# Block-diagonal causal self-attention: scores by sequence in 128x64 column tiles, the mask added by VectorE

## The chip, the cores and the metric

The kernel runs on one core of a Trainium2 chip. The time is that of the device for one execution, in microseconds (us), and the median of several executions is compared. The engines are called PE (TensorE, matrix products), DVE (VectorE), ACT (ScalarE), POOL (GpSimd) and SP (SyncE, which issues the DMAs). Each works through its own queue in order, and they wait for each other on semaphores.

## What is computed

The program is a perceiver of two layers on x, 8 sequences of 64 tokens of width 256 (512 tokens in all). In each layer a cross-attention, a self-attention and a gated or expert feed-forward block are added to x. The change touches the first self-attention, 16 heads of width 128. The reference of that block:

```python
def _L0_attn_ref(x, W_K, W_Q, W_V, W_O):
    k = jnp.einsum('ihd,bpd->biph', W_K, x)
    q = jnp.einsum('ihd,bpd->biph', W_Q, x)
    v = jnp.einsum('ihd,bpd->biph', W_V, x)
    scores = jnp.einsum('biph,biqh->biqp', k, q)
    mask = jnp.tril(jnp.ones((pos, pos), dtype=x.dtype))
    masked = scores * mask - jnp.float32(10000000000.0) * (1.0 - mask)
    attn = jax.nn.softmax(masked / jnp.sqrt(jnp.float32(d_head)), axis=-1)
    z = jnp.einsum('biqp,biph->biqh', attn, v)
    z_flat = jnp.transpose(z, (0, 2, 1, 3)).reshape(b, pos, -1)
    return jnp.einsum('df,bqf->bqd', W_O, z_flat)
...
x = x + _L0_attn_ref(_layernorm(x, axis=-1), L0_attn_W_K, L0_attn_W_Q, L0_attn_W_V, L0_attn_W_O)
```

A token attends only to earlier tokens of its own sequence, so of the 512x512 scores of a head only eight diagonal blocks of 64x64 count.

## The kernel before

All stages stand one after another in one program, each engine with its own written-out order. The 512 tokens are four tiles (`TT = 4`) of 128 partitions, so each tile holds two sequences. In the first self-attention (`l0_attn`, once for each engine) the 16 heads are taken in pairs `n`, `u` being the head in the pair; a loop of four passes with two pairs each makes eight pairs. The weights of a pair come in one DMA into `wa[k]`, two buffers in turn, and SP loads the pair after next once the output projection of a pair is done.

For one pair PE does, in this order: keys and queries of both heads, transposed (L800, eight matmuls of 512 columns into banks 0, 1, 3, 4); the scores (L808 and L811); values of token tiles 0 to 2 for both heads (L817); the turn of the first head's probabilities (L825, `transpose`); values of tile 3; the turn of the second head; the mix of values and probabilities (L839); the output projection (L846, banks 2 and 5). ACT copies keys out of PSUM into `kaT` (L1361), computes the exponentials with a bias from the row maximum and sums them by row in the same instruction (L1365), and copies the turned probabilities to `paT` (L1370). DVE copies queries to `qaT` (L1780), takes the row maximum (L1783) and scales it (L1784), inverts the sums (L1787), normalizes (L1789), copies the values to `va` (L1792), copies the mix to `zaT` (L1795) and adds the projection to x (L1811).

The scores of a head fill a bank of 512 columns: four 128x128 blocks, one for each token tile. The mask of such a block, 0 where query and key are in one sequence and the key isn't later, and -1e10 elsewhere, is first put into the bank by a bf16 matmul of an identity with the mask, and the products are accumulated on it:

```python
pe.matmul(bank[6 + u], ident_b[:], causal_b[:].unsqueeze(1).broadcast_to([P, TT, P]),
          start=True, stop=False, skip_group_check=True)
```

So half of each block is masked to zero probability, but is carried through the maximum, exponential, normalization, turn and copy. `chain(...)` on DVE increments a semaphore after an instruction and makes DVE wait for it, so that the next instruction may read what this one wrote. Every f32 matmul shows in the trace as two records, a transpose as one.

What sets the order around the change: the values of the first three tiles stand between scores and first turn, and the fourth between the two turns, so that PE has work during the softmax.

Of the kernel before, what the change touches and what calls it, by code (L numbers as in the profile page):

```python
# [31 lines left out]
P = 128  # L32
# [98 lines left out]
def build(nc, a, out, stages=(1, 2, 3, 4, 5, 6)):  # L131
    with ExitStack() as ctx:
# [138 lines left out]
        a_summed = sem("a_summed")  # L271
# [110 lines left out]
        ident_b = sb("ident_b", [P, P], BF16)  # L382
        causal_b = sb("causal_b", [P, P], BF16)
        masks_ready = sem("masks_ready")
# [252 lines left out]
        def _(pe):  # L637
# [151 lines left out]
            def l0_attn():  # L789
                pe.wait_ge(masks_ready, 1)  # L790
                with pe.Fori(0, HA // 4) as i:
                    for k in range(2):
# [11 lines left out]
                        for u in range(2):  # L804

                            pe.wait_ge(ka_ready, 2 * n + u + 1)
                            pe.wait_ge(qa_ready, 2 * n + u + 1)
                            pe.matmul(bank[6 + u], ident_b[:], causal_b[:].unsqueeze(1).broadcast_to([P, TT, P]),  # L808
                                      start=True, stop=False, skip_group_check=True)
                            for t in range(TT):  # L810
                                mm = pe.matmul(bank[6 + u][:, t * P:(t + 1) * P], qaT[:, u, t * P:(t + 1) * P],  # L811
                                               kaT[:, u, t * P:(t + 1) * P], start=False, stop=True, skip_group_check=True)
                            mm.then_inc(a_scored, 1)
# [8 lines left out]
                        def turn(u):  # L822
                            pe.wait_ge(a_normed, 2 * n + u + 1)
                            for t in range(TT):
                                mm = pe.transpose(bank[3 * u][:, t * P:(t + 1) * P], pa[:, u, t, :], ident)  # L825
# [443 lines left out]
        def _(act):  # L1269
# [85 lines left out]
            def l0_attn():  # L1355
                with act.Fori(0, HA // 4) as i:
                    for k in range(2):
# [4 lines left out]
                        for u in range(2):  # L1362
                            act.wait_ge(a_maxed, 2 * n + u + 1)
                            for t in range(TT):
                                e = act.activation(pa[:, u, t, :], bank[6 + u][:, t * P:(t + 1) * P], ACT.Exp, bias=maxa[:, u, t:t + 1],  # L1365
                                                   scale=HDA ** -0.5, accum_out=suma[:, u, t:t + 1])
                            e.then_inc(a_exped, 1)
                        for u in range(2):
                            act.wait_ge(a_turned, 2 * n + u + 1)
                            act.activation(paT[:, u, :, :].rearrange("p t q -> p (t q)"), bank[3 * u], ACT.Copy).then_inc(paT_ready, 1)  # L1370
# [175 lines left out]
        def _(pool):  # L1546
            def l0_xattn():

                pool.wait_ge(consts_loaded, 16)
# [64 lines left out]
        def _(v):  # L1614
# [40 lines left out]
            def begin():  # L1655
# [27 lines left out]
                v.tensor_copy(ident_b[:], ident)  # L1683
                v.tensor_copy(causal_b[:], const("causal")).then_inc(masks_ready, 1)
# [87 lines left out]
            def l0_attn():  # L1772
                PER_PAIR = 2
# [393 lines left out]
```

## Time and profile before

| what | us |
|---|---|
| median of 3 runs | 941.88 (941.0 to 943.59) |
| the profiled execution | 943.21 |
| its span, first to last instruction | 941.4 |
| PE busy | 885.4 (94% of the span) |
| PE weight loads busy | 591.3 (63%) |
| ACT busy | 445.7 (47%) |
| DVE busy | 395.7 (42%) |
| POOL busy | 34.3 (4%) |

The profile is that of one execution. PE's busy time holds the drain of each matmul, so neighbouring records overlap, and a busy PE isn't PE at its peak. Weight loads overlap matmuls. The chain of work that ended last is by 80% PE's, and the lines of the first self-attention stand in it with 6% (L800), 3% (L817) and 3% (L846). That stage runs from about 163 to 317 us of the span.

### The profile page before, as it was taken

The numbers are of one execution on the slowest core, as the hardware profiler recorded it, in microseconds if no ns is written. First come the engines' busy times: TensorE is split into PE (matmuls) and PEld (weight loads), VectorE is DVE, ScalarE is ACT, GpSimd is POOL, SyncE is SP. The second block draws the span as 40 slices with busy tenths as digits, with TensorE's granted clock in tenths as the row PEclk, the third lists the DMA queues.
The fourth block names the chain that finished last, engine by engine and source line by source line (L and its number), as shares of the span: only waits on it lengthen the run. The fifth ranks groups of instructions, "written<-read, shape, count | busy, mean of one in ns | idle before, by whom it ended". The sixth has DMA issues, their size and how long they took to land.

```text
span 941.4 us, 27833 instructions
## 1 busy us (share of the span) xinstructions
PE 885.4 (94%) x11562; PEld 591.3 (63%) x11562; DVE 395.7 (42%) x877; ACT 445.7 (47%) x826; POOL 34.3 (4%) x56
## 2 busy tenths in 40 slices
PE   6999996999999899999999999999999997679998
PEld 4788885677766545566666566666666565465555
DVE  3666665345444543323233232323232231565444
ACT  2777772223222333655566555665656555252111
POOL 0111110000000000000000000000000000300000
PEclk9999997999999899999999999999999999699999
DMA  4333332111116100234332433324332424001221
GB/s 131 63 63 63 63 66 87 39 51 45 45 69 193 34 0 1 48 63 80 61 64 61 75 76 53 75 58 81 68 60 58 75 36 111 1 1 42 93 67 40
DMA packets 57707, 57.80 MB, mean 61 GB/s; under 512 B 13716, under 2 KB 53652, under 8 KB 56468
## 3 DMA queue, kind: packets, MB, share of 16 engines
q1 hardware_dynamic: 57620, 56.49, 26.6%
q8 instruction: 73, 1.20, 0.5%
q14 instruction: 14, 0.11, 0.0%
HBM read 41.95 MB, written 0.52 MB: 45 GB/s over the span
## 4 chain that ended last, share of the span: by engine, by line
PE 80%; ACT 5%; DVE 5%; DMA 5%; issue 3%; SPq 2%; DVEq 0%
PE banks L1044 10%; PE banks L985 8%; PE banks L1012 7%; PE banks L1059 6%; PE banks L800 6%; PE banks L869 6%; DMA qaT<-r_heads 4%; ACT wa L1430 3%; PE banks L846 3%; PE banks L817 3%; PE banks L876 3%; PE banks L752 3%; PE banks L926 2%; PE banks L694 2%; PE banks L703 2%
## 5 line engine op out<-in xcount | busy, mean ns | idle before, releaser
L1430 ACT ACTIVATE wa<-banks 128x1024 f32<-128x1024 f32 x192 | 186.1, 1021 | 129.5 <-PE banks L1044 129.5
L1044 PE MATMUL banks<-q1bd,k1n 32*128 32x256 f32 (+1 forms) x1664 | 118.7, 399 | 9.2 <-ACT wa L1430 5.3
L1012 PE MATMUL banks<-w,big 128*32 128x256 f32 x1664 | 109.3, 381 | 0.0
L985 PE MATMUL banks<-big,w 128*32 128x384 f32 (+1 forms) x1024 | 102.5, 518 | 0.0
L1059 PE MATMUL banks<-wa,big 128*32 128x128 f32 x3072 | 101.5, 273 | 0.0
L1059 PEld LDWEIGHTS banks<-wa,big 128*32 128x32 f32 x3072 | 87.5, 110 | 15.3 <-issue 1.0
L1044 PEld LDWEIGHTS banks<-q1bd,k1n 32*128 32x128 f32 (+1 forms) x1664 | 73.8, 180 | 33.5 <-ACT wa L1430 12.9
L1012 PEld LDWEIGHTS banks<-w,big 128*32 128x32 f32 x1664 | 50.0, 110 | 58.3 <-issue 37.6
L1840 DVE COPY big<-banks 128x256 f32<-128x256 f32 x100 | 42.4, 424 | 100.6 <-PE banks L1012 99.8
L869 PE MATMUL banks<-xnT,ffn_w 128*128 128x512 f32 x136 | 61.0, 602 | 0.0
L800 PE MATMUL banks<-xnT,wa 128*128 128x512 f32 x128 | 58.6, 612 | 0.8 <-ACT xnT L1292 0.8
L985 PEld LDWEIGHTS banks<-big,w 128*32 128x32 f32 x1024 | 26.8, 109 | 50.7 <-issue 50.7
L1361 ACT ACTIVATE kaT<-banks 128x512 f32<-128x512 f32 x16 | 9.6, 597 | 87.5 <-PE banks L800 87.5
L1823 DVE COPY pa<-banks 128x384 f32<-128x384 f32 x32 | 17.8, 556 | 69.2 <-PE banks L985 69.1
L869 PEld LDWEIGHTS banks<-xnT,ffn_w 128*128 128x128 f32 x136 | 26.2, 194 | 29.8 <-issue 29.4
L800 PEld LDWEIGHTS banks<-xnT,wa 128*128 128x128 f32 x128 | 25.1, 197 | 29.7 <-issue 29.3
L1700 DVE TENSOR_REDUCE m_tile<-banks 128x8 f32<-128x1024 f32 x26 | 31.9, 1225 | 27.5 <-PE banks L722 27.5
L1823 DVE COPY paT<-banks 128x384 f32<-128x384 f32 (+1 forms) x30 | 18.6, 620 | 48.5 <-PE banks L985 48.4
L1336 ACT ACTIVATE probs0T<-banks 128x512 f32<-128x512 f32 x50 | 27.3, 595 | 19.4 <-PE banks L752 19.4
L1711 DVE TENSOR_TENSOR probs<-banks,m_new 128x512 f32<-128x512 f32 x52 | 33.5, 687 | 3.2
L1331 ACT ACTIVATE probs<-probs 128x512 f32<-128x512 f32 x50 | 30.6, 630 | 7.9 <-DVE probs L1711 7.9
L1780 DVE COPY qaT<-banks 128x512 f32<-128x512 f32 x16 | 11.1, 692 | 47.4 <-PE banks L800 47.4
(287 smaller groups left out, 1249.7 us busy)
## 6 DMA issues: line engine op xcount, KB each, us to landing
big<-in_ctxT SPq DMA_DIRECT2D x24, 384.0 KB, 4.7
qaT<-r_heads SPq DMA_DIRECT2D x96, 96.0 KB, 3.3
wa<-in_wa SPq DMA_DIRECT2D x8, 1024.0 KB, 4.9
ffn_w<-in_gu SPq DMA_DIRECT2D x17, 256.0 KB, 2.8
big<-in_ctxT SPq DMA_DIRECT2D x8, 512.0 KB, 4.7
qaT<-r_heads SPq DMA_DIRECT2D x28, 128.0 KB, 4.0
ctx_k<-in_ctxT SPq DMA_DIRECT2D x27, 128.0 KB, 2.0
ctx_v<-in_ctxT SPq DMA_DIRECT2D x26, 128.0 KB, 2.0
```

The source lines that it names most:

```text
L800: mm = pe.matmul(bank[3 * u + j], w[:, o:o + HDA], xnT[:, c, :], start=(c == 0), stop=(c == DC - 1))
L869: mm = pe.matmul(bank[2 * (k % 2) + j][0:width, :], wgu[k][:, c, j, 0:width], xnT[:, c, :], start=(c == 0), stop=(c == DC - 1))
L985: mm = pe.matmul(key_bank(n, m)[own, 0:w], w1[:, 1, c, m * P + q * QR:m * P + (q + 1) * QR], ctxc[j][:, :, c, :], start=(c == 0), stop=(c ...
L1012: mm = pe.matmul(value_bank(b, t)[own], ctxc[j][:, t - CHUNK[j], c, own], w1[:, 2, c, :], start=(c == 0), stop=(c == DC - 1), skip_group_c ...
L1044: mm = pe.matmul(bank[4 + q][0:keys, m * 256:(m + 1) * 256], k1n[j % 2][own, m, o:o + keys], q1bd[u][own, m, :, :].rearrange("p h q -> p ( ...
L1059: mm = pe.matmul(bank[3][32 * q:32 * q + 32, s * P:(s + 1) * P], v1[0:keys, j % 2, t - CHUNK[j], g, :], p1_half(t, half)[0:keys, at:at + P ...
L1331: act.activation(probs0[:, 4 * m:4 * m + 4, :], probs0[:, 4 * m:4 * m + 4, :], ACT.Exp).then_inc(exped, 1)
L1430: act.activation(p1_half(t, m)[0:keys, :], pair[2 + m][0:keys, :], ACT.Exp, scale=HD1 ** -0.5).then_inc(p1_ready, 1)
L1700: v.tensor_reduce(m_tile[:].rearrange("p (q m) -> p q m", m=DC), raw, AX.X, ALU.max).then_inc(tile_maxed, 1)
L1711: v.tensor_tensor(probs0[:, own, :].rearrange("p (q m) k -> p q m k", m=DC), raw[:, 2 * h:2 * h + 2], m_new[:, own].rearrange("p (q m) -> ...
L1823: v.tensor_copy(k1f[j % 2][:, m, 0:w], bank[m][:, 0:w]).then_inc(k1_copied, 1)
L1840: v.tensor_copy(v1[:, j % 2, t - CHUNK[j], :, 0:2 * HD1], bank[2][:, 0:D].rearrange("p (g j) -> p g j", g=G1))\
```

## The change

A head's scores become eight matmuls of 64 queries by 64 keys. The 64 queries are the stationary operand and fill one half of the array's columns, and so one half of the bank's partitions: `p` is that half, `g` one of four groups of 64 columns. Group `g` and half `p` hold sequence `g % 2` of token tile `g // 2 * 2 + p`. The bank then holds 256 columns without any masked-out block. DVE adds the 64x64 causal mask `causal_s` while it brings the scores from PSUM to `pa` in SBUF, and takes the row maximum from there. ACT computes the exponentials in place, four of 64 columns. DVE normalizes 256 columns. PE turns two 128x128 blocks instead of four. Since the mix still takes 128x128 blocks of `paT`, ACT copies what was turned into the diagonal 64x64 blocks of `paT`, in two copies, one for each half of the partitions. The other blocks are set to zero once, by a POOL memset at the start. The identity and mask in bf16 and the semaphores `masks_ready` and `a_summed` go; DVE's number of chained waits per pair rises from 2 to 6.

```diff
@@ -268,7 +268,6 @@
         a_maxed = sem("a_maxed")
         a_exped = sem("a_exped")
         a_normed = sem("a_normed")
-        a_summed = sem("a_summed")
         a_turned = sem("a_turned")
         paT_ready = sem("paT_ready")
         a_mixed = sem("a_mixed")
@@ -379,9 +378,8 @@
         vblk = gate[:].rearrange("p t f -> p (t f)")[:, 0:2 * TT * W1].rearrange("p (b t h j) -> p b t h j", b=2, t=TT, h=2)
         maxb = sb("maxb", [P, TT, HB])
         sumb = sb("sumb", [P, TT, HB])
-        ident_b = sb("ident_b", [P, P], BF16)
-        causal_b = sb("causal_b", [P, P], BF16)
-        masks_ready = sem("masks_ready")
+        causal_s = sb("causal_s", [P, S])
+        paT_zeroed = sem("paT_zeroed")
 
         wb_loaded = sem("wb_loaded")
         qkv_projected = sem("qkv_projected")
@@ -787,7 +785,6 @@
                     mm.then_inc(out0_projected, 1)
 
             def l0_attn():
-                pe.wait_ge(masks_ready, 1)
                 with pe.Fori(0, HA // 4) as i:
                     for k in range(2):
                         n = i * 2 + k
@@ -805,11 +802,11 @@
 
                             pe.wait_ge(ka_ready, 2 * n + u + 1)
                             pe.wait_ge(qa_ready, 2 * n + u + 1)
-                            pe.matmul(bank[6 + u], ident_b[:], causal_b[:].unsqueeze(1).broadcast_to([P, TT, P]),
-                                      start=True, stop=False, skip_group_check=True)
-                            for t in range(TT):
-                                mm = pe.matmul(bank[6 + u][:, t * P:(t + 1) * P], qaT[:, u, t * P:(t + 1) * P],
-                                               kaT[:, u, t * P:(t + 1) * P], start=False, stop=True, skip_group_check=True)
+                            for g in range(TT):
+                                for p in range(2):
+                                    at = (g // 2 * 2 + p) * P + g % 2 * S
+                                    mm = pe.matmul(bank[6 + u][p * S:(p + 1) * S, g * S:(g + 1) * S], qaT[:, u, at:at + S],
+                                                   kaT[:, u, at:at + S], start=True, stop=True, skip_group_check=True)
                             mm.then_inc(a_scored, 1)
                         def values(t):
                             for c in range(DC):
@@ -821,8 +818,8 @@
 
                         def turn(u):
                             pe.wait_ge(a_normed, 2 * n + u + 1)
-                            for t in range(TT):
-                                mm = pe.transpose(bank[3 * u][:, t * P:(t + 1) * P], pa[:, u, t, :], ident)
+                            for h in range(2):
+                                mm = pe.transpose(bank[3 * u][:, h * P:(h + 1) * P], pa[:, u, h, :], ident)
                             mm.then_inc(a_turned, 1)
 
                         values(0)
@@ -1353,6 +1350,7 @@
                        .then_inc(o0T_ready, 1)
 
             def l0_attn():
+                act.wait_ge(paT_zeroed, 1)
                 with act.Fori(0, HA // 4) as i:
                     for k in range(2):
                         n = i * 2 + k
@@ -1361,13 +1359,17 @@
                             act.activation(kaT[:, u, :], bank[3 * u], ACT.Copy).then_inc(ka_ready, 1)
                         for u in range(2):
                             act.wait_ge(a_maxed, 2 * n + u + 1)
-                            for t in range(TT):
-                                e = act.activation(pa[:, u, t, :], bank[6 + u][:, t * P:(t + 1) * P], ACT.Exp, bias=maxa[:, u, t:t + 1],
-                                                   scale=HDA ** -0.5, accum_out=suma[:, u, t:t + 1])
+                            for g in range(TT):
+                                own = pa[:, u, g // 2, g % 2 * S:(g % 2 + 1) * S]
+                                e = act.activation(own, own, ACT.Exp, bias=maxa[:, u, g:g + 1], scale=HDA ** -0.5, accum_out=suma[:, u, g:g + 1])
                             e.then_inc(a_exped, 1)
                         for u in range(2):
                             act.wait_ge(a_turned, 2 * n + u + 1)
-                            act.activation(paT[:, u, :, :].rearrange("p t q -> p (t q)"), bank[3 * u], ACT.Copy).then_inc(paT_ready, 1)
+                            for b in range(2):
+                                own = slice(b * S, (b + 1) * S)
+                                c = act.activation(paT[own, u, :, b * S:(b + 1) * S],
+                                                   bank[3 * u][own, 0:2 * P].rearrange("p (t q) -> p t q", t=TT), ACT.Copy)
+                            c.then_inc(paT_ready, 1)
 
             def router(r):
                 act.wait_ge(r_shifted, r * R1 + 1)
@@ -1546,6 +1548,7 @@
         def _(pool):
             def l0_xattn():
 
+                pool.memset(paT[:], 0.0).then_inc(paT_zeroed, 1)
                 pool.wait_ge(consts_loaded, 16)
                 pool.wait_ge(plan_ready, 1)
                 n_tiles = pool.value_load(plan[0:1, COUNT_AT:COUNT_AT + 1], min_val=1, max_val=NT)
@@ -1680,8 +1683,8 @@
                 v.wait_ge(w0_loaded, 32)
                 for i in range(1, TT, 2):
                     place_rows(1, i)
-                v.tensor_copy(ident_b[:], ident)
-                v.tensor_copy(causal_b[:], const("causal")).then_inc(masks_ready, 1)
+                v.tensor_copy(causal_s[0:S, :], const("causal")[0:S, 0:S])
+                chain(v.tensor_copy(causal_s[S:P, :], const("causal")[S:P, S:P]))
 
             def l0_xattn():
                 v.wait_ge(plan_ready, 1)
@@ -1770,7 +1773,7 @@
                 chain(v.tensor_tensor(x[:, own, :], x[:, own, :], scratch[:, own, :], ALU.add))
 
             def l0_attn():
-                PER_PAIR = 2
+                PER_PAIR = 6
 
                 def pairs(i, last):
                     for k in range(2):
@@ -1780,14 +1783,16 @@
                             v.tensor_copy(qaT[:, u, :], bank[3 * u + 1]).then_inc(qa_ready, 1)
                         for u in range(2):
                             v.wait_ge(a_scored, 2 * n + u + 1)
-                            chain(v.tensor_reduce(maxa[:, u, :], bank[6 + u].rearrange("p (t k) -> p t k", t=TT), AX.X, ALU.max))
+                            probs = pa[:, u, 0:2, :].rearrange("p h (b k) -> p (h b) k", b=2)
+                            chain(v.tensor_tensor(probs, bank[6 + u][:, 0:TT * S].rearrange("p (t k) -> p t k", t=TT),
+                                                  causal_s[:].unsqueeze(1).broadcast_to([P, TT, S]), ALU.add))
+                            chain(v.tensor_reduce(maxa[:, u, :], probs, AX.X, ALU.max))
                             v.tensor_scalar(maxa[:, u, :], maxa[:, u, :], -HDA ** -0.5, None, ALU.mult).then_inc(a_maxed, 1)
                         for u in range(2):
                             v.wait_ge(a_exped, 2 * n + u + 1)
-                            v.reciprocal(suma[:, u, :], suma[:, u, :]).then_inc(a_summed, 1)
-                            v.wait_ge(a_summed, 2 * n + u + 1)
-                            v.tensor_tensor(pa[:, u, :, :], pa[:, u, :, :],
-                                            suma[:, u, :].unsqueeze(2).broadcast_to([P, TT, P]), ALU.mult).then_inc(a_normed, 1)
+                            chain(v.reciprocal(suma[:, u, :], suma[:, u, :]))
+                            probs = pa[:, u, 0:2, :].rearrange("p h (b k) -> p (h b) k", b=2)
+                            v.tensor_tensor(probs, probs, suma[:, u, :].unsqueeze(2).broadcast_to([P, TT, S]), ALU.mult).then_inc(a_normed, 1)
                             v.wait_ge(va_projected, 2 * n + u + 1)
                             v.tensor_copy(va[:, 2 * u:2 * u + 2, :].rearrange("p t f -> p (t f)"), bank[2 + 3 * u]).then_inc(va_ready, 1)
                         for u in range(2):
```

On PE, in the loop over the pairs of heads, the scores and turns of one pair stood like this before (`banks` are PSUM banks, `cst` holds the identity; the shape is that of the output or moving operand):

```order
L800 MATMUL banks<-xnT,wa 128x512 x8
L803 ISA
L806 ISA
L808 MATMUL banks<-causal_b,ident_b 128x512
L811 MATMUL banks<-kaT,qaT 128x128 x4
L806 REGISTER_ALU
L808 MATMUL banks<-causal_b,ident_b 128x512
L811 MATMUL banks<-kaT,qaT 128x128 x4
L817 MATMUL banks<-wa,xnT 128x256 x6
L825 MATMUL banks<-cst,pa 128x128 x4
```

The same place on PE after the change:

```order
L797 MATMUL banks<-xnT,wa 128x512 x8
L800 ISA
L803 ISA
L808 MATMUL banks<-kaT,qaT 64x64 x8
L803 REGISTER_ALU
L808 MATMUL banks<-kaT,qaT 64x64 x8
L814 MATMUL banks<-wa,xnT 128x256 x6
L822 MATMUL banks<-cst,pa 128x128 x2
```

Nothing changed its place; the mask's matmul is gone, the scores are twice as many and a quarter as large, and the turns are half as many.

On DVE, in the same loop, from the second copy of queries to the first copy of values, before:

```order
L1780 COPY qaT<-banks 128x512
L1783 TENSOR_REDUCE maxa<-banks 128x4
L119 ISA
L1784 TENSOR_SCALAR maxa<-maxa 128x4
L1783 TENSOR_REDUCE maxa<-banks 128x4
L119 REGISTER_ALU
L1784 TENSOR_SCALAR maxa<-maxa 128x4
L1787 RECIPROCAL suma<-suma 128x4
L1789 TENSOR_TENSOR pa<-pa,suma 128x512
L1792 COPY va<-banks 128x512
```

And after:

```order
L1783 COPY qaT<-banks 128x512
L1787 TENSOR_TENSOR pa<-banks,causal_s 128x256
L119 ISA
L1789 TENSOR_REDUCE maxa<-pa 128x4
L119 REGISTER_ALU
L1790 TENSOR_SCALAR maxa<-maxa 128x4
L1787 TENSOR_TENSOR pa<-banks,causal_s 128x256
L119 REGISTER_ALU
L1789 TENSOR_REDUCE maxa<-pa 128x4
L119 REGISTER_ALU
L1790 TENSOR_SCALAR maxa<-maxa 128x4
L1793 RECIPROCAL suma<-suma 128x4
```

An addition stands ahead of each maximum, and each new chained wait has a register instruction.

## Rows read from the trace of the kernel before

**Rows 1.** Windows: span, us, busy of PE, PEld, DVE, ACT, POOL, clock, DMA share, GB/s.

```profile
203.14:222.11 18.97, 18.97 (x91) 13.75 (x90) 8.81 (x17) 5.29 (x20) 0.00 (x0) 1.00 0.16 55
222.11:241.09 18.98, 18.98 (x92) 13.75 (x91) 8.82 (x17) 5.29 (x20) 0.00 (x0) 1.00 0.16 55
800.00:820.00 20.00, 13.56 (x78) 10.18 (x79) 9.20 (x30) 3.97 (x15) 4.39 (x10) 0.66 0.00 1
```

**Rows 2.** Timeline of one pair: start, length, engine, line, output<-inputs, shapes, records.

```profile
203.14 7.03 PE L800 MATMUL banks<-xnT,wa 128*128 128x512 f32 x16
...
210.20 0.69 DVE L1780 COPY qaT<-banks 128x512 f32<-128x512 f32 x1 [2.74 <-PE banks L800]
...
210.22 1.05 PE L811 MATMUL banks<-kaT,qaT 128*128 128x128 f32 x8
...
211.31 0.69 DVE L1783 TENSOR_REDUCE maxa<-banks 128x4 f32<-128x512 f32 x1 [0.41 <-PE banks L811]
...
212.04 0.17 DVE L1784 TENSOR_SCALAR maxa<-maxa 128x4 f32<-128x4 f32 x1
...
212.22 2.76 PE L817 MATMUL banks<-wa,xnT 128*128 128x256 f32 x12
212.24 0.37 ACT L1365 ACTIVATE pa<-banks,maxa 128x128 f32<-128x128 f32 x1 [1.44 <-DVE maxa L1784]
...
213.78 0.18 DVE L1787 RECIPROCAL suma<-suma 128x4 f32<-128x4 f32 x1 [0.47 <-ACT pa L1365]
...
213.99 0.69 DVE L1789 TENSOR_TENSOR pa<-pa,suma 128x512 f32<-128x512 f32 x1
...
214.60 0.68 DVE L1792 COPY va<-banks 128x512 f32<-128x512 f32 x1
...
214.81 0.60 PE L825 MATMUL banks<-cst,pa 128*128 128x128 f32 x4
...
215.25 1.03 PE L817 MATMUL banks<-wa,xnT 128*128 128x256 f32 x4
215.41 0.69 DVE L1789 TENSOR_TENSOR pa<-pa,suma 128x512 f32<-128x512 f32 x1
...
216.15 0.66 PE L825 MATMUL banks<-cst,pa 128*128 128x128 f32 x4
216.31 0.69 DVE L1792 COPY va<-banks 128x512 f32<-128x512 f32 x1 [0.21 <-PE banks L817]
...
217.81 0.69 DVE L1795 COPY zaT<-banks 128x512 f32<-128x512 f32 x1 [0.80 <-PE banks L839]
...
218.56 3.72 PE L846 MATMUL banks<-wa,zaT 128*128 128x256 f32 x16
```

**Rows 3.** Timeline: PE in column tiles, in the first cross-attention and second self-attention.

```profile
63.09 0.65 PE L763 MATMUL banks<-probs0T,v 128*32 128x64 f32 x32
...
826.87 1.13 PE L1192 MATMUL banks<-gate,paT 128*64 128x34 f32 x32
...
827.92 0.44 PE L1145 MATMUL banks<-cst,big 128*128 128x128 f32 x2
```

**Rows 4.** Groups by line and shape: busy us, mean ns of one, idle before.

```profile
L763 PE MATMUL banks<-probs0T,v 128*32 128x64 f32 x800 | 16.4, 222 | 0.0
...
L1313 ACT ACTIVATE v<-banks 128x128 f32<-128x128 f32 x50 | 10.9, 275 | 0.0
...
L1370 ACT ACTIVATE paT<-banks 128x512 f32<-128x512 f32 x16 | 9.6, 598 | 8.8 <-PE banks L825 8.8
...
L1848 DVE TENSOR_TENSOR on<-banks,rden 128x256 f32<-128x256 f32 x9 | 3.8, 425 | 0.3
...
L1572 POOL MEMSET big<- 128x2048 f32 x1 | 1.8, 1806 | 195.9 <-PE banks L926 195.9
...
L1974 DVE TENSOR_REDUCE rmax<-pr 128x4 f32<-128x128 f32 x1 | 0.3, 286 | 0.4 <-ACT pr L1375 0.4
```

**Rows 5.** Timeline of POOL: its first work.

```profile
19.18 0.61 POOL L1558 TENSOR_TENSOR q0bd<-cst,q0T 128x256 f32<-128x256 f32 x1 [18.70 <-ACT q0T L1299]
```

## The prediction

> **What bounds the kernel now.** I read the windows first: one pass of the loop body over a pair of heads in the first self-attention takes 18.97 us at the full clock, 2.4 GHz, and PE is marked busy through all of it [rows 1]. That mark is no proof that PE is the limit, since a record counts as busy while it drains. So I went to the timeline of one pair [rows 2] and looked at each hand-over. The pair after it is the same to 0.01 us, and I take all eight as alike, so what counts is microseconds per pair, times 8. Of the 941.4 us span, 8 x 18.97 = 152 us belong to this loop.
>
> The hand-overs, in the pair that begins at 203.14. DVE's copy of qaT for the second head ends at 210.20 + 0.69 = 210.89, and PE can't start that head's scores earlier. Values start at 212.22. The first turn starts at 214.81, though its input was normalized at 213.99 + 0.69 = 214.68, so PE decides here. The last values start at 215.25 and drain at 216.28, and DVE starts the second va copy at 216.31; its note of 0.21 idle for PE says that it waited, so PE decides again. That copy ends at 217.00 and releases the second half of the first mix, whose end lets DVE copy zaT at 217.81, and PE starts the output projection at 218.56, 0.06 after that copy's end. From 217.00 to 218.56 there are only steps that the change leaves alone. **So a pair gains what the end of the second va copy gains.** Two lines lead to it: PE's (second scores, values, first turn, last values) and the softmax chain over DVE and ACT.
>
> **What the change removes, adds and moves, per pair.**
>
> *Scores.* Before, a head has a 512-wide bf16 mask matmul and four 128-wide f32 matmuls in two records each; two heads fill 210.22 to 212.22. Now a head has 8 matmuls of 64 stationary by 64 moving columns, 16 records, alternating between two column halves. No row has this shape. From below: with 64 moving columns on four column quarters, 32 records took 0.65 - 0.22 us, 14 ns each ([rows 3]; 0.22 is one record, [rows 4]). Four at once at 14 make 56 ns for one alone, so two at once give 28 ns. The matmul with 64 stationary columns on alternating halves took (1.13 - 0.22)/31 = 29 ns per record with only 34 moving columns [rows 3]: the bound there is the weight load or a lone matmul of 34 columns, and either allows 28 to 30 here. I take 28, 0.45 us a head. From above: the halves don't overlap, 53 to 56 ns, 0.85 us.
>
> Each change of tile shape also has a gap: after the last record of the 128x64 group began (826.87 + 1.13 - 0.22 = 827.78) the next 128x128 matmul began at 827.92 instead of 0.03 later [rows 3]. I put 0.10 before the first scores and 0.15 after the last. The Trainium skill (TensorEngine Tiling, Tiling Modes, Key Properties) says that a change of tiling mode drains TensorE; the trace agrees with a part of that, 0.14 us. By a full drain, the 0.22 of that record, the values would start 0.07 later and the forecast would be 0.6 us higher.
>
> *PE's line.* The second scores begin at 210.95 (the copy's end and 0.06), take 0.45, and the shape change 0.15: values at 211.55, 0.67 earlier. From values to first turn 214.81 - 212.22 = 2.59 as now: 214.14. The turn has 2 records for 4, 0.22 for 0.44. Last values with drain 1.03: 214.36 + 1.03 = 215.39. Then 0.03 and the copy's 0.68: 216.10. Before, 217.00: **0.90 us per pair**. What PE saves in the first scores and the second turn only becomes waiting, from 210.55 to 210.95 and ahead of the second turn.
>
> *The softmax chain, is it in time?* The first scores drain by 210.55 + 0.22 = 210.77, and DVE is free at 210.89. Add of 256 elements from PSUM 0.425 [rows 4]; maximum over 256, between the 128-wide form's 0.286 [rows 4] and the 512-wide one's 0.69 [rows 2], 0.42; scale 0.17; 0.04 ahead of each (the maximum ends at 212.00, the scale starts at 212.04; it had a register instruction ahead of it as the new waits have). Sum 1.135, ready at 212.03 for 212.21 now: the chain got dearer by 0.23 and starts 0.42 earlier.
> Exponentials: first start to reciprocal is 213.78 - 212.24 = 1.54 with 128 columns. ACT's slope is (598 - 275)/384 = 0.84 ns a column [rows 4], so 64 fewer save 0.053 in each of four, 1.33. The upper end is 1.54, if the accumulator reads set the pace. Reciprocal at 212.06 + 1.33 = 213.39, normalization 0.21 later (213.99 - 213.78) and 0.425 long: 214.02, and 0.06 to PE, 214.08. PE comes at 214.14: in time by 0.06. The second head's exponentials end at about 214.6, its normalization at 215.25, under PE's last values. So the chain stays just below PE's line. With exponentials at 1.54 the first turn starts at 214.29 and the pair gains 0.75.
>
> *The block copies.* ACT makes two copies of 256 columns over half the partitions per head, for one of 512 at 0.60. By the 128-column form and the slope one takes 0.275 + 0.107 = 0.385, two overlapped 0.66. The second turn runs at 215.30 and is released by 215.77, so they are done at 216.43. The second half of the mix can use them from 216.7: hidden, with 0.3 to spare. Upper end: 0.60 each, 1.1 for both; done at 216.87, projection 1.1 after that (release, 8 records, release), at 217.95, and 0.61 gained instead of 0.90.
>
> *At nothing.* The POOL memset of paT (1024 columns; one of 2048 took 1.8 us, [rows 4]) stands ahead of POOL's first work, which waits for q0T until 19.18 [rows 5], so all is hidden; if it weren't, 0.9 us once. Two small mask copies replace two casts at the end of DVE's opening; ACT's one wait for the memset and PE's removed one for the masks lie long after both. The wa loads are issued a pair ahead and move with PE.
>
> Total 8 x 0.90 = 7.2 us. The profiled execution took 943.21 (span 941.4 and 1.8 outside it): 936.0. It stands 1.3 above the median of 941.88, with which results are compared: **934.7**.
>
> **Rivals.** (1) *One cost at its upper end, still faster.* Unpaired scores: values at 210.10 + 2 x 0.85 + 0.15 = 211.95, the second va copy ends at 216.50, 0.50 a pair, 4 us, 937.9. Slow block copies: 4.9 us, 937.0. Long exponentials: 6 us, 935.9. For: none of these shapes has a row. Against: the column-tiled rows run at the rate of tiles that overlap.
> (2) *No change that can be told.* A measurement tells about 0.3%, 2.8 us, 0.35 a pair. Slow block copies behind a second turn made late: by unpaired scores (215.63) the projection starts at 218.3, by long exponentials (215.68) at 218.35. Either leaves 0.2 to 0.3 a pair, 2 us, 939.9.
> (3) *Slower: weight loads that neither shrink nor overlap.* If each of the 32 score records takes what a 128-column record takes now, 0.107 us (the first turn's four in 0.44), values start at 210.10 + 3.42 + 0.15 = 213.67, 1.45 later than now; less the 0.22 of the turn, 1.23 a pair, 9.8 us, 951.7. It decides from 69 ns a record, where values start at 212.45 = 210.25 + 32 x 0.069 and the turn's 0.22 is used up. The 29 ns row speaks against it.
> The Trainium skill (TensorEngine Tiling, Gotcha 2: Feature Incompatibilities) says that column tiling rules out fast weight loads, which would push towards (3). The column-tiled rows here, 14 and 29 ns a record, show no such cost.
> (4) *The clock.* A stretch in which PE is busy for 13.56 of 20 us has 0.66 of the full clock [rows 1]. The new waits are 0.4 and 0.1 us in 18, so I count this inside (3).
>
> **How the numbers follow.** The forecast, PE's line with short exponentials, 0.60: 934.7. Rival 1, 0.20. Rival 2, 0.11. Rivals 3 and 4, 0.09. So faster by over 0.3% (under 939.1) 0.80, within 0.11, slower 0.09. Low end: without gaps at the shape changes DVE could start the last va copy 0.15 earlier, 1.05 a pair, 8.4 us, 933.5; the runs before reach 0.9 under their median, 932.6, and as much again for other gaps that close: 931.7. High end: the 937.9 of unpaired scores and the 1.7 by which the runs before reach above their median, with 0.4 towards rival 2, 940.0.
>
> **What would show it.** A pair should take 18.07 us. Score records 28 ns apart, values from 0.6 after the second qaT copy's end, exponentials 0.30 from start to start, block copies under 0.4 each, and the second va copy still waiting for PE. If that copy doesn't wait, the softmax chain decides; if the projection starts late after zaT's first copy, the block copies do. Score records over 69 ns apart, or a pair of 18.97 or more, would prove me wrong.

## The result, and the profile after

Twelve runs of the changed kernel have a median of 936.52 us (934.17 to 940.77), twelve of the kernel before 941.93 us (940.58 to 945.96). The ratio is 0.9942, 95% interval 0.9927 to 0.9958: 5.4 us faster, with 4.0 to 6.9 by that interval. The forecast was 934.7, 7.2 us faster.

The profiled execution took 935.75 us (span 933.6). In the windows that part the span before, in and behind the stage of the first self-attention (us, then busy time of PE, PEld, DVE, ACT and POOL, clock, DMA share, GB/s), the kernel before had:

```profile
0.00:162.87 162.87, 139.87 (x2021) 115.61 (x2021) 103.55 (x264) 96.71 (x253) 16.20 (x31) 0.97 0.33 77
162.87:313.43 150.56, 150.56 (x704) 107.80 (x705) 68.42 (x125) 42.35 (x160) 0.00 (x0) 0.99 0.23 74
313.43:941.40 627.97, 594.96 (x8839) 367.90 (x8838) 223.75 (x488) 306.67 (x413) 18.07 (x25) 0.98 0.27 54
```

and the changed kernel, with one pair as its last row:

```profile
0.00:160.95 160.95, 137.30 (x2020) 114.53 (x2021) 103.45 (x264) 96.47 (x253) 17.11 (x32) 0.98 0.33 78
160.95:305.70 144.75, 142.13 (x784) 96.52 (x784) 65.96 (x141) 43.72 (x176) 0.00 (x0) 0.99 0.24 77
305.70:933.60 627.90, 594.39 (x8840) 367.42 (x8838) 223.17 (x488) 306.53 (x413) 18.01 (x25) 0.98 0.27 54
217.76:236.06 18.30, 17.97 (x101) 12.36 (x100) 8.51 (x19) 5.46 (x22) 0.00 (x0) 1.00 0.15 57
```

The two profiled executions differ by 943.21 - 935.75 = 7.5 us, which looks like the forecast's 7.2. It is a coincidence. 1.92 us of it come from the stretch ahead of the loop (162.87 against 160.95), which the change leaves alone but for DVE's mask copies and POOL's hidden memset; the clock there is 0.98 for 0.97, and in the profiled runs below that stretch ends anywhere from 160.17 to 162.99. Outside the span 0.34 us are lost again: 943.21 - 941.4 = 1.81 before, 935.75 - 933.6 = 2.15 now. That part is 2.1 to 2.3 us in every run that contains the change and 1.8 in every run of the kernel before; what it consists of was not looked into.

The loop's stage gave 150.56 - 144.75 = 5.81, and 0.41 of that is the first pair's. Its projection is longer than the 7.03 us of the others:

```profile
162.87 9.35 PE L800 MATMUL banks<-xnT,wa 128*128 128x512 f32 x16 [0.76 <-ACT xnT L1292]
160.95 8.94 PE L797 MATMUL banks<-xnT,wa 128*128 128x512 f32 x16 [0.81 <-DVE xnT L1641]
```

The first line is the kernel before, the second the changed one. The granted clock over these two stretches is 0.76 and 0.79, so part of each ran at the lower level of 1.2 GHz, and 9.35 - 8.94 = 0.41 is no saving of the change. **From the second pair on, a pair went from 18.97 [rows 1] to 18.30, not to 18.07**: 0.67 us, and 8 x 0.67 = 5.4, which agrees with the medians, though their interval would allow other sums as well. From the second pair on the period repeats to 0.01 us within a run (0.04 once), while whole runs of one kernel lie up to 0.7% apart, so below I judge by the period and give the median beside it.

The changed pair that starts at 217.76, as timeline (start, length, engine, line, output<-inputs, shapes, records), in the place of [rows 2]:

```profile
224.72 0.69 PE L808 MATMUL banks<-kaT,qaT 128*64 128x64 f32 x16
224.83 0.69 DVE L1783 COPY qaT<-banks 128x512 f32<-128x512 f32 x1 [2.74 <-PE banks L797]
225.64 0.58 PEld L808 LDWEIGHTS banks<-kaT,qaT 128*64 128x64 f32 x16 [0.37 <-ACT kaT L1359]
225.67 0.69 PE L808 MATMUL banks<-kaT,qaT 128*64 128x64 f32 x16 [0.26 <-DVE qaT L1783]
226.28 2.46 PEld L814 LDWEIGHTS banks<-wa,xnT 128*128 128x128 f32 x12
226.28 2.86 PE L814 MATMUL banks<-wa,xnT 128*128 128x256 f32 x12
226.57 0.35 ACT L1364 ACTIVATE pa<-pa,maxa 128x64 f32<-128x64 f32 x1 [1.15 <-DVE maxa L1790]
226.83 0.19 ACT L1364 ACTIVATION_READ_ACCUMULATOR pa<-pa,maxa 128x1 f32 x1
226.92 0.33 ACT L1364 ACTIVATE pa<-pa,maxa 128x64 f32<-128x64 f32 x1
...
228.04 0.18 DVE L1793 RECIPROCAL suma<-suma 128x4 f32<-128x4 f32 x1 [0.52 <-ACT pa L1364]
...
228.25 0.42 DVE L1795 TENSOR_TENSOR pa<-pa,suma 128x256 f32<-128x256 f32 x1
...
228.98 0.38 PE L822 MATMUL banks<-cst,pa 128*128 128x128 f32 x2
...
229.19 1.03 PE L814 MATMUL banks<-wa,xnT 128*128 128x256 f32 x4
...
230.26 0.69 DVE L1797 COPY va<-banks 128x512 f32<-128x512 f32 x1 [0.26 <-PE banks L814]
...
230.53 0.77 ACT L1370 ACTIVATE paT<-banks 64x256 f32<-64x256 f32 x2 [0.37 <-PE banks L822]
...
231.01 1.41 PEld L836 LDWEIGHTS banks<-paT,va 128*128 128x128 f32 x12 [0.26 <-DVE va L1797]
231.76 0.69 DVE L1800 COPY zaT<-banks 128x512 f32<-128x512 f32 x1 [0.80 <-PE banks L836]
...
232.50 3.72 PE L843 MATMUL banks<-wa,zaT 128*128 128x256 f32 x16
```

The scores run as foreseen: 16 records in 0.69 with 0.22 for the last [rows 4] are (0.69 - 0.22)/15 = 31 ns apart. The second head's scores wait for its qaT copy, which ends at 225.52. The second va copy still waits for PE, and ends at 230.95, 13.19 into the pair (13.86 before, 12.96 forecast). From there to the projection it is 1.55, as before (1.56). So the missing 0.23 (0.90 forecast, 0.67 measured) lies ahead of that copy, on PE's line. The groups by line and shape (busy us, mean ns of one, idle before) give the new instructions' prices, in the place of [rows 4]; the addition and the maximum take the 0.42 that was forecast for each:

```profile
L1364 ACT ACTIVATE pa<-pa,maxa 128x64 f32<-128x64 f32 x64 | 21.3, 335 | 9.2 <-DVE maxa L1790 9.2
L1370 ACT ACTIVATE paT<-banks 64x256 f32<-64x256 f32 x32 | 12.1, 378 | 3.6 <-PE banks L822 3.0
...
L1787 DVE TENSOR_TENSOR pa<-banks,causal_s 128x256 f32<-128x256 f32 x16 | 6.7, 421 | 0.0
L1789 DVE TENSOR_REDUCE maxa<-pa 128x4 f32<-128x256 f32 x16 | 6.7, 420 | 0.5
```

### The profile page after: what moved, and what is told of

Its sections match the earlier page's. It is cut to its first block, busy times and chain, and to the rows that moved or that the text cites. A ratio compares the mean times of both kernels' runs of the same rounds, so it can differ in the third digit from the quotient of the medians.

```text
span 933.6 us, 28051 instructions
## 1 busy us (share of the span) xinstructions
PE 873.8 (94%) x11642; PEld 578.5 (62%) x11642; DVE 392.6 (42%) x893; ACT 446.7 (48%) x842; POOL 35.1 (4%) x57
## 4 chain that ended last, share of the span: by engine, by line
PE 79%; DVE 6%; DMA 5%; ACT 5%; issue 3%; SPq 2%; DVEq 0%
PE banks L1041 10%; PE banks L982 8%; PE banks L1009 7%; PE banks L866 7%; PE banks L1056 6%; PE banks L797 6%; DMA qaT<-r_heads 4%; ACT wa L1432 3%; PE banks L814 3%; PE banks L843 3%; PE banks L873 3%; PE banks L750 3%; PE banks L923 2%; PE banks L692 2%; PE banks L701 2%
## 5 line engine op out<-in xcount | busy, mean ns | idle before, releaser
L814 PE MATMUL banks<-wa,xnT 128*128 128x256 f32 x128 | 31.1, 386 | 0.0
```

The costliest lines, as they stand in the source:

```text
L814: mm = pe.matmul(bank[2 + 3 * (t // 2)][:, (t % 2) * D:(t % 2 + 1) * D], xnT[:, c, t * P:(t + 1) * P], w[:, o:o + D], start=(c == 0), stop ...
```

## Experiments

**Is the first turn on the path?** Each head is turned with four transposes again, two of them repeats into unused columns.

```diff
-for h in range(2):
-    mm = pe.transpose(bank[3 * u][:, h * P:(h + 1) * P], pa[:, u, h, :], ident)
+for h in (2, 3, 0, 1):
+    mm = pe.transpose(bank[3 * u][:, h * P:(h + 1) * P], pa[:, u, h % 2, :], ident)
```

> The changed kernel with the two dropped transposes per head put back (two blocks are turned twice, the extra ones into columns that nobody reads). Theory A, PE's line decides (second scores, values, first turn, last values, second va copy): the first turn's 0.22 us lies on it, the second turn's is covered by the wait for that copy. A pair goes from 18.30 to 18.52 us, the kernel from 936.5 to 938.3. Theory B, the softmax chain over VectorE and ScalarE decides the first turn: the pair stays within 0.05 of 18.30 and the kernel at 936.5.

Measured: a pair 18.52, 0.22 more; median 938.62, ratio to the kernel before 0.9973 [0.9955, 0.9991]. Both turns got longer, so it has to be seen which one counts. This line is from the pair that starts at 219.41:

```profile
232.12 0.69 DVE L1797 COPY va<-banks 128x512 f32<-128x512 f32 x1 [0.48 <-PE banks L814]
```

The second va copy starts 12.71 into the pair, for 12.50 in the changed kernel, and still waits for PE's last values, which follow the first turn and precede the second. So the first turn's two records are worth their own 0.22, and the first turn stands on the line that sets the pair.

**Do the two column halves overlap?** The loops over tiles and halves trade places, so that four matmuls in a row use the same half.

```diff
-for g in range(TT):
-    for p in range(2):
+for p in range(2):
+    for g in range(TT):
```

> The changed kernel with each head's eight score matmuls in another order: four on one column half, then four on the other, so that neighbours never sit on different halves but once. If the halves overlap when they alternate (31 ns a record), a head now needs 0.85 us and more in place of 0.50; the first head's surplus is covered by the wait for the queries' copy, the second's is not: the pair goes to 18.65 us and the kernel to 939.3. If the alternation gave nothing, the pair stays at 18.30 and the kernel at 936.5.

Measured: a pair 18.55, median 939.67, ratio 0.9983 [0.9966, 0.9999]. Its timeline, same columns:

```profile
224.85 1.88 PE L808 MATMUL banks<-kaT,qaT 128*64 128x64 f32 x32
...
224.96 0.69 DVE L1783 COPY qaT<-banks 128x512 f32<-128x512 f32 x1 [2.74 <-PE banks L797]
...
226.66 2.86 PE L814 MATMUL banks<-wa,xnT 128*128 128x256 f32 x12
```

32 records in 1.88 are (1.88 - 0.22)/31 = 54 ns apart, against 31 in the changed kernel: 1.7 times. So matmuls on different halves overlap, and in this kernel they do so when neighbours in the program use different halves. The loss is 0.25 and not more because the slower first scores fill the wait for the second copy, which is gone here: values start 8.77 into the pair (which starts at 217.89) instead of 8.52. This is also the price of rival 1's unpaired scores: 0.42 of the gain left, where I had 0.50.

**Is the softmax chain below PE's line?** The maximum is left out (a constant takes its place; the exponentials start earlier).

```diff
-chain(v.tensor_reduce(maxa[:, u, :], probs, AX.X, ALU.max))
-v.tensor_scalar(maxa[:, u, :], maxa[:, u, :], -HDA ** -0.5, None, ALU.mult).then_inc(a_maxed, 1)
+v.tensor_scalar(maxa[:, u, :], eps[:, 0:1].broadcast_to([P, TT]), -HDA ** -0.5, None, ALU.mult).then_inc(a_maxed, 1)
```

> The changed kernel without the row maximum: the reduction of 256 elements is left out and the bias of the exponentials is a constant, so 0.42 + 0.04 us less on VectorE per head, ahead of the exponentials. Theory A (PE's line decides): the first turn still waits for PE's values, the pair gains at most 0.05, the kernel stays at 936.5 to 936.1. Theory B (softmax chain decides): both heads' turns come 0.4 us earlier, the pair is 17.9, the kernel 933.2.

Measured: a pair 18.30, the same to 0.01; median 936.92, ratio 0.9956 [0.9940, 0.9971]. Its timeline:

```profile
227.25 0.42 DVE L1794 TENSOR_TENSOR pa<-pa,suma 128x256 f32<-128x256 f32 x1
...
228.43 0.38 PE L822 MATMUL banks<-cst,pa 128*128 128x128 f32 x2
```

The normalization ends at 227.67, 0.76 before PE turns; in the changed kernel 0.31 (228.67 and 228.98). The chain got 0.45 faster and the turn stayed where it was in the pair (11.21 into it, for 11.22): the chain does not decide.

**Does the second qaT copy hold PE's line?** The last quarter of the key and query projection is made in two halves of 256 columns, in different banks; ACT copies the first half while the second is projected, DVE the other. Keys are announced as soon as they are projected, and the waits are matched to that.

```diff
-for c in range(DC):
...
-    mm = pe.matmul(bank[3 * u + j], w[:, o:o + HDA], xnT[:, c, :],
-                   start=(c == 0), stop=(c == DC - 1))
+for to, cols in ([(bank[7][:, 2 * P:], slice(0, 2 * P)), (bank[4][:, 2 * P:], slice(2 * P, T))]
+                 if u and j else [(bank[3 * u + j], slice(0, T))]):
+    for c in range(DC):
...
+        mm = pe.matmul(to, w[:, o:o + HDA], xnT[:, c, cols],
+                       start=(c == 0), stop=(c == DC - 1))
+    mm.then_inc(kqa_projected, 1)
...
+act.activation(qaT[:, 1, 0:2 * P], bank[7][:, 2 * P:], ACT.Copy).then_inc(ka_ready, 1)
...
-v.tensor_copy(qaT[:, u, :], bank[3 * u + 1]).then_inc(qa_ready, 1)
+own = slice(2 * P * u, T)
+v.tensor_copy(qaT[:, u, own], bank[3 * u + 1][:, own]).then_inc(qa_ready, 1)
```

> The changed kernel with the wait for the second head's queries taken down: keys are announced as soon as they are projected, the queries' first half goes to another PSUM bank and is copied by ScalarE, VectorE copies only the second half, 0.42 in place of 0.69 us. Theory A (the 0.4 us in which PE waits between the two heads' scores are on the line): second scores 0.3 earlier; the softmax chain, which ends 0.3 before the first turn's start, then takes over, so the pair gains 0.15 to 0.3, to 18.0 to 18.15, and the kernel goes to 934.1 to 935.3. Theory B (softmax chain decides already): no change from 936.5.

Measured: a pair 18.12; median 936.11, ratio 0.9943 [0.9921, 0.9964]. Its timeline:

```profile
225.46 1.27 PE L810 MATMUL banks<-kaT,qaT 128*64 128x64 f32 x32
...
229.47 0.20 PEld L824 LDWEIGHTS banks<-cst,pa 128*128 128x128 f32 x2 [0.35 <-DVE pa L1800]
...
229.75 1.03 PE L816 MATMUL banks<-wa,xnT 128*128 128x256 f32 x4
...
230.79 0.20 PEld L824 LDWEIGHTS banks<-cst,pa 128*128 128x128 f32 x2 [0.42 <-DVE pa L1800]
...
230.82 0.69 DVE L1802 COPY va<-banks 128x512 f32<-128x512 f32 x1
```

All 32 score records run without a wait, (1.27 - 0.22)/31 = 34 ns apart. So the copy was the wait. But only 0.18 comes of it: the first turn's weight load now waits 0.35 and the second's 0.42 for the normalizations. The second va copy still starts 0.04 after the drain of PE's last values (229.75 + 1.03 = 230.78), as in the changed kernel, and these values follow the first turn. So with the queries' wait gone the softmax chain decides, by way of the first turn. Over the whole kernel the 0.18 (1.4 us) can't be told from nothing: the intervals of this and the changed kernel overlap.

**What does a change of tile shape cost by itself?** In the kernel before, one matmul of 64x64 in a column tile is put between the second scores and the values; its result is not used.

```diff
+pe.matmul(bank[2][0:S, 0:S], qaT[:, 1, 0:S], kaT[:, 1, 0:S], start=True, stop=True, skip_group_check=True)
```

> The kernel before the change with one 64x64 matmul in a 128x64 column tile put between the second scores and the values (its result is overwritten), so two changes of tile shape and next to no work. If a change of shape costs what the traces show around the changed kernel's scores (0.10 going in, 0.15 coming out, and 0.11 more in the values' run behind it, whose first weight load isn't hidden), the pair goes from 18.97 to 19.35 to 19.4 us and the kernel from 941.9 to 945. If only the gap of 0.14 per change counts, 19.3 and 944.5. If shape changes cost nothing, 19.03 and 942.4.

Measured: a pair 19.43, 0.46 more than before; median 944.95, ratio 1.0033 [1.0017, 1.0048]. Its timeline:

```profile
231.08 1.05 PE L811 MATMUL banks<-kaT,qaT 128*128 128x128 f32 x8
...
232.07 0.33 PE L814 MATMUL banks<-kaT,qaT 128*64 128x64 f32 x2
...
232.32 2.46 PEld L818 LDWEIGHTS banks<-wa,xnT 128*128 128x128 f32 x12
232.33 2.86 PE L818 MATMUL banks<-wa,xnT 128*128 128x256 f32 x12
...
235.02 0.60 PE L826 MATMUL banks<-cst,pa 128*128 128x128 f32 x4
```

The pair starts at 222.90, so values start 9.43 into it, for 9.08 before [rows 2]: 0.35. Two records on one half are 0.11 of that by the 54 ns above, and 0.24 the two gaps; I had assumed 0.25 for a pair of gaps. In this trace the two records themselves start 0.11 apart (0.33 - 0.22), so 0.05 of the 0.24 may be theirs, and the two gaps are 0.19 to 0.24. But from values to turn it is 235.02 - 232.33 = 2.69 where it was 2.59: another 0.10, inside the first run after the change back. The values' 12 records take 2.86 here and in the changed kernel, and 2.76 before, and their first weight load starts with PE instead of ahead of it, as the next experiment shows.

The Trainium skill (TensorEngine Tiling, Tiling Modes, Key Properties) says that switching the tiling mode drains TensorE. The trace agrees that the switch is not free, with 0.19 to 0.24 us for both ways and 0.10 behind. Whether the drain is a full one the trace can't decide: in the changed kernel the last score record starts at 226.14 and lasts 0.22, and the values start at 226.28, not at 226.36; but the profile models where a matmul's record ends, so the 0.08 between them is no proof.

**What was the mask matmul worth?** The kernel before, with the mask left out; so its time is one for other work.

```diff
-pe.matmul(bank[6 + u], ident_b[:], causal_b[:].unsqueeze(1).broadcast_to([P, TT, P]),
-          start=True, stop=False, skip_group_check=True)
...
-    kaT[:, u, t * P:(t + 1) * P], start=False, stop=True, skip_group_check=True)
+    kaT[:, u, t * P:(t + 1) * P], start=True, stop=True, skip_group_check=True)
```

> The kernel before the change with the mask's matmul left out (so nothing is masked): one part of the change alone. The second head's 0.21 us lie on PE's line, the first head's end in the wait for the second head's queries. Pair 18.97 to 18.76, kernel 941.9 to 940.2. If the first head's counts as well, 18.55 and 938.5; if the softmax decided, no change.

Measured: a pair 18.77, 0.20 less than before; median 941.12, ratio 0.9987 [0.9971, 1.0002]. Its timeline:

```profile
230.38 2.46 PEld L815 LDWEIGHTS banks<-wa,xnT 128*128 128x128 f32 x12
230.49 2.76 PE L815 MATMUL banks<-wa,xnT 128*128 128x256 f32 x12
...
233.08 0.60 PE L823 MATMUL banks<-cst,pa 128*128 128x128 f32 x4
```

The pair starts at 221.62, so the values start 8.87 into it, for 9.08 before: 0.21. Of two mask matmuls only the second head's stood on the line; the other hid behind the copy. That is seen in the period alone: the interval of the whole runs holds 1. Without a change of shape the values' first weight load starts at 230.38, 0.11 before the first matmul, and values to turn take 2.59.

**Is the tail behind the last values on the path, too?** In the changed kernel the last value block goes to a bank of its own, ACT copies it and DVE the third, and they share the second head's two block copies; with waits to match.

```diff
-mm = pe.matmul(bank[2 + 3 * (t // 2)][:, (t % 2) * D:(t % 2 + 1) * D],
+mm = pe.matmul(bank[(2, 2, 5, 7)[t]][:, (t % 2) * D:(t % 2 + 1) * D],
...
+act.activation(va[:, 3, :], bank[7][:, 2 * P:], ACT.Copy).then_inc(paT_ready, 1)
...
+v.tensor_copy(va[:, 2, :], bank[5][:, 0:2 * P]).then_inc(va_ready, 1)
+v.wait_ge(a_turned, 2 * n + 2)
+v.tensor_copy(paT[0:S, 1, :, 0:S], bank[3][0:S, 0:2 * P].rearrange("p (t q) -> p t q", t=TT)).then_inc(va_ready, 1)
```

> The changed kernel with the copies between the last values and the projection shared out: the last value tile goes to another PSUM bank and is copied by ScalarE, VectorE copies the third tile ahead of it, and of the second head's two block copies each engine makes one. The first mix no longer waits (0.35 us now) for the second value copy. Pair 18.30 to 17.95, kernel 936.5 to 933.7. If the second head's blocks or the copy of zaT decide instead, at most 0.1 per pair.

Measured: a pair 17.97; median 934.46, ratio 0.9921 [0.9903, 0.9940]. Its timeline:

```profile
229.69 0.42 DVE L1807 COPY va<-banks 128x256 f32<-128x256 f32 x1
...
229.82 0.20 PEld L822 LDWEIGHTS banks<-cst,pa 128*128 128x128 f32 x2 [0.24 <-DVE pa L1802]
...
230.03 0.38 ACT L1373 ACTIVATE va<-banks 128x256 f32<-128x256 f32 x1
230.10 1.95 PE L840 MATMUL banks<-paT,va 128*128 128x128 f32 x16
230.30 0.42 DVE L1809 COPY paT<-banks 64x256 f32<-64x256 f32 x1 [0.19 <-PE banks L822]
230.44 0.38 ACT L1377 ACTIVATE paT<-banks 64x256 f32<-64x256 f32 x1
231.20 0.69 DVE L1812 COPY zaT<-banks 128x512 f32<-128x512 f32 x1 [0.48 <-PE banks L840]
```

The pair starts at 217.53. Two copies side by side, the later done at 230.41, 12.88 into the pair, take the place of one that ended at 13.19, and the first zaT copy starts 13.67 into it, for 14.00: 0.33. The mix now runs without a wait (1.95 for 16 records). So the second va copy is indeed where PE's line and the tail join. The shared block copies went in with it and were not tried apart, but in the changed kernel nothing waited for them. Of the versions that leave nothing out, this one has the lowest median and the shortest period, if by no more than 0.01 us from the next experiment's.

**Do the two add?** Both edits, the halved queries and the shared tail.

> The queries in halves and the shared tail together. With queries in halves the softmax chain decides both turns (second turn released 0.42 after PE's last values), and the mix starts at 12.59 in place of 12.57 us into the pair, so what is left of the tail's gain is the earlier second value and block copies: pair 18.12 to 17.95, about the same as the tail alone, kernel 933.5. If gains added up, 17.75 and 932.

Measured: a pair 17.98; median 934.96, ratio 0.9927 [0.9909, 0.9945]. They don't add. The second turn's weight load waits 0.42 for the softmax chain:

```profile
230.78 0.20 PEld L824 LDWEIGHTS banks<-cst,pa 128*128 128x128 f32 x2 [0.42 <-DVE pa L1807]
```

The pair starts at 218.47, so this load starts 12.31 into it. With the shared tail alone it already waited, by 0.24, for the same normalization, and started at 12.29. What the queries' halves save ahead of the second turn is lost in that wait.

**Is it the softmax chain that keeps them from adding?** The same once more, with the maximum left out as above.

> Queries in halves and shared tail, with the row maximum left out as before. In that kernel the second turn waits 0.42 for the softmax chain. If that chain is what kept the two gains from adding up, the second turn now follows PE's last values: pair 17.98 to 17.63, kernel 932. If something else does (the block copies, the copy of zaT), the pair stays at 17.98.

Measured: a pair 17.61; median 930.86, ratio 0.9891 [0.9865, 0.9918]. Yes: leaving out the maximum gave nothing in the changed kernel, and 0.37 here.

**The changed kernel and the shared tail again, on one chip.**

> The changed kernel as it is, on the same chip as the kernel with the shared tail, to compare the two. Both theories: a pair 18.30, kernel 936.5 (0.994 of before).

> The kernel with the shared tail once more, beside the changed kernel. Its pair is 17.97, so it should be 8 x 0.33 = 2.6 us below the changed kernel: 933.9, 0.9915 of before. If the gain at the loop's end is given back later, the two are equal.

Measured: pairs of 18.30 and 17.97, medians of 935.68 (ratio 0.9949 [0.9929, 0.9969]) and 934.82 (0.9927 [0.9906, 0.9947]). The periods differ by 0.33 x 8 = 2.6 us, the medians by 0.9, and their intervals overlap. That the shared tail gains in the loop is shown; how much of it whole runs keep isn't settled by nine runs against five.

## Why the prediction was right, and where it missed

*The mechanism was right.* A pair gained what the end of the second va copy gained, and that copy still waits for PE. The first turn, the mask matmul of one head, and the second qaT copy lie where the prediction has them (the first, sixth and fourth experiment), and the chain is late only after PE's line is shortened. By place, the 0.67 are 0.57 between the end of the second qaT copy and the values (1.33 before, 0.76 now; 0.20 of it is the mask matmul) and 0.23 in the first turn, less 0.11 in the first run behind the change of shape and 0.02 in hundredths.

*Two terms of the sum were mis-sized*, both on PE's line, and made 0.90 into 0.67:
- "The second scores begin at 210.95 (the copy's end and 0.06)". They begin 0.15 after the copy's end, and their weight load 0.12 after it (225.64 and 225.52). The 0.06 came from the projection's start after zaT, and holds there still (0.05). That is 0.09. The kernel before had shown it at the very place: its second qaT copy ends at 210.89 [rows 2], and the weight load that waits for it starts 0.12 later, in a line that the prediction did not look at:

```profile
211.01 0.10 PEld L808 LDWEIGHTS banks<-causal_b,ident_b 128*128 128x128 bf16 x1
```

A release is best read at the hand-over that it is used for. Why this one is slower was not tried.

- "From values to first turn 214.81 - 212.22 = 2.59 as now". 2.70 now. A change of shape costs again in the first run behind it: the first weight load is not hidden. I had only priced the gap. That is 0.11, and the fifth and sixth experiment show it with and without a change of shape (2.69 and 2.59).
- The other 0.03 are a hundredth here and there: the first copy's end 7.76 for 7.75 into the pair, scores to values 0.61 for 0.60, turn to values 0.21 for 0.22, the copy 0.73 with its release for 0.71.

In scores to values two errors cancel: records 31 ns apart and not 28 cost 0.05, and the gap behind them is 0.11 and not 0.15.

*The softmax chain* was dearer than forecast: first exponential to reciprocal is 228.04 - 226.57 = 1.47, between my 1.33 and the upper end of 1.54. They come 0.33 to 0.35 apart, where I expected 0.30, and each is followed by an accumulator read of 0.19. It cost nothing, for two reasons: the first exponential starts 8.81 into the pair where I had 8.92 (212.06 - 203.14), so the normalization ends at 10.91 where I had 10.88; and PE came later than I had it, so the margin is 0.31 to the turn's first matmul. A release takes 0.06 of that, so PE could turn at most 0.25 earlier before the chain held it. The fourth experiment bears this out: its pair starts at 218.49 and its first turn at 229.47, 10.98 into it for 11.22, so 0.24 earlier; and as that turn's weight load is no longer ahead of it, the values behind it (229.75) come only 0.17 earlier.

*The block copies* take 0.378 each and 0.77 for two, for a forecast of 0.385 and 0.66. They end at 231.30; the mix's row shows a wait for va and none for them: hidden. *At nothing*: the memset (0.77 to 1.72 us of the span) is hidden, and the stage behind the loop takes 627.90 for 627.97. But the 1.8 us outside the span, which the sum kept as they were, became 2.15. And the eight pairs that the prediction took as alike are seven: the first runs partly at the lower clock, in both kernels.

*The rivals.* Unpaired scores, slow block copies and slow weight loads didn't happen: 31 ns a record is under the 69 from which rival 3 decides. The clock didn't fall: it is 1.00 in the pair, with PE busy for 17.97 of 18.30 us now. Long exponentials happened by two thirds without becoming the limit. The time, 1.8 us above the forecast, is among those that rival 1 gives for one cost at its upper end, 935.9 to 937.9, but the costs that made it, a release and a weight load, were none of its cases.

## What to carry to other kernels

When matmuls are cut into column tiles, let neighbours in the program alternate between the halves (31 against 54 ns a record here), and count what a change of shape and back costs on the path, here about 0.3 us: two gaps, and the first weight load behind it. Read each hand-over's delay where it will be used. Work removed from one engine counts up to the next hand-over it waits at; here the first head's savings became waiting and the second head's counted in full. And when one wait is shortened, ask first which chain lies next, and by how much: two edits worth 0.18 and 0.33 alone were worth 0.32 together, until the softmax chain was cut as well.

## What the runs showed of the hardware

- f32 matmuls of 64 stationary by 64 moving columns: 31 to 34 ns a record on alternating halves, 54 on one half.
- A change of tile shape and back: 0.19 to 0.24 us of gaps and 0.10 us for a weight load that no longer runs ahead of its matmul.
- An exponential with its sum read from the accumulator comes every 0.33 us at 64 columns. Four and the release of the reciprocal take 1.47, and took 1.54 at 128 columns [rows 2]: 0.02 less for each, where ACT's slope for plain copies had promised 0.05. The source moved from PSUM to SBUF with it, and the two were not tried apart.
- PE's first weight load starts 0.05 us after DVE's copy where the projection waits for it (232.45 and 232.50), and 0.12 where the scores do, in both kernels. What makes the difference is open.
